# Three buffers for the halves of f and its scaled copy, with the transposes counted by slot

## The diff under test

`fp` gets three slots, chosen as those of `ft` are: slot 2 for the last group of an image, otherwise the parity of the group. ScalarE and GpSimd no longer wait for the transpose of the group before they write `fp`. The one semaphore `t_done` becomes three, one for each slot, and TensorE waits for the count of its own slot. To make room in SBUF, the raw convolution weights lie in slot 2 of `ft` and the squares in `wn`, both at the start of the program only.

```diff
--- before.py
+++ after.py
@@ -91,7 +91,7 @@
 
         f_pair = sb("f_pair", [P, TILES, 2, TILE])
 
-        fp = sb("fp", [P, 2, TILES * 2 * TILE], F16)
+        fp = sb("fp", [P, 3, 2, TILES * 2 * TILE], F16)
 
         ft = sb("ft", [P, 3, 2, TILES * CM], F16)
         o_hi = sb("o_hi", [P, 2, 2, BAND], F32R)
@@ -110,7 +110,8 @@
         tap_rows = [sb("tap_rows1", [P, K1, K1]), sb("tap_rows2", [P, K2, K2])]
         lines = [sb("lines1", [P, K1, WIN_COLS]), sb("lines2", [P, K2, WIN_COLS])]
         band_term = sb("band_term", [P, K1, WIN_COLS])
-        wconv_raw = sb("wconv_raw", [P, C])
+
+        wconv_raw = ft[:, 2, :, :].rearrange("p a m -> p (a m)")[:, 0:2 * C].bitcast(F32)
         wfuse_raw = sb("wfuse_raw", [P, 2, CM])
         wconv_t = sb("wconv_t", [P, CT, CM])
         wn_hi = sb("wn_hi", [P, CT, CM], F32R)
@@ -137,7 +138,8 @@
         bconv_scaled = sb("bconv_scaled", [P, 1])
         shift_pair = sb("shift_pair", [P, CT, 2])
         wn = sb("wn", [P, CT, CM])
-        wsq = sb("wsq", [P, C])
+
+        wsq = wn[:, :, :].rearrange("p t o -> p (t o)")
         wnorm2 = sb("wnorm2", [P, C // CPG])
         wnorm = sb("wnorm", [P, C // CPG])
         wreach = sb("wreach", [P, 1])
@@ -214,7 +216,7 @@
         gf_ready = sem("gf_ready")
         fh_ready = sem("fh_ready")
         fl_ready = sem("fl_ready")
-        t_done = sem("t_done")
+        t_done = [sem(f"t_done{k}") for k in range(3)]
         windows_read = sem("windows_read")
         sp_paced = sem("sp_paced")
         dve_paced = sem("dve_paced")
@@ -236,6 +238,10 @@
             j = j % GROUPS
             return 2 if j == GROUPS - 1 else j % 2
 
+        def turned(n, j):
+
+            return 16 * (n + 1) if j == GROUPS - 1 else 16 * (GROUPS // 2 * n + j // 2 + 1)
+
         def group_no(n, j):
             return GROUPS * n + j
 
@@ -265,7 +271,7 @@
                              x_chunks[n, :, :, j * CHUNK:(j + 1) * CHUNK]).then_inc(signal, 16)
 
             load(0, 0, first_loaded[0])
-            sp.dma_start(wconv_raw[:, :], w_conv).then_inc(params_loaded, 16)
+            sp.dma_start(wconv_raw, w_conv).then_inc(params_loaded, 16)
             sp.dma_start(wfuse_raw[:, :, :], w_fuse.rearrange("(h p) c -> p h c", p=P)).then_inc(params_loaded, 16)
             sp.dma_start(bconv[:, :], b_conv.rearrange("(p a) -> p a", a=1)).then_inc(params_loaded, 16)
             for h in range(2):
@@ -294,7 +300,7 @@
                     sp.wait_ge(windows_read, g - 1)
                     sp.sem_inc(sp_paced, 1)
                 sp.dma_start_transpose(ft[:, sl, :, :].rearrange("p a (q c) -> p (a q) c", c=CM),
-                                       fp[:, :, :].rearrange("p a m -> p (a m)")).then_inc(t_done, 16)
+                                       fp[:, sl, :, :].rearrange("p a m -> p (a m)")).then_inc(t_done[sl], 16)
 
             def store(k, loads=True, earlier=True):
 
@@ -373,11 +379,10 @@
                     pool.tensor_tensor(x_lo[:, s, t, 0:CHUNK], x_ring[:, t, bass.ds(at, CHUNK)],
                                        x_hi[:, s, t, 0:CHUNK].bitcast(F32), ALU.subtract).then_inc(xl_ready, 1)
 
-            def rest_of_f(g):
+            def rest_of_f(g, j):
+                s = small_slot(j)
                 pool.wait_ge(fh_ready, g + 1)
-                if not isinstance(g, int) or g > 0:
-                    pool.wait_ge(t_done, 16 * g)
-                pool.tensor_tensor(fp[:, 1, :], f_all, fp[:, 0, :], ALU.subtract).then_inc(fl_ready, 1)
+                pool.tensor_tensor(fp[:, s, 1, :], f_all, fp[:, s, 0, :], ALU.subtract).then_inc(fl_ready, 1)
 
             def split_shift(n):
 
@@ -412,7 +417,7 @@
                     else:
                         split_x(g, k, at)
                     if not final or j + CONV_LEAD < GROUPS:
-                        rest_of_f(group_no(n, j + CONV_LEAD))
+                        rest_of_f(group_no(n, j + CONV_LEAD), j + CONV_LEAD)
 
             split_x(0, 0, 0)
 
@@ -449,9 +454,9 @@
             split_x(1, 1, CHUNK)
             split_shift(0)
             rest_of_weights(0)
-            rest_of_f(0)
+            rest_of_f(0, 0)
             split_x(2, 2, 2 * CHUNK)
-            rest_of_f(1)
+            rest_of_f(1, 1)
             with pool.Fori(0, N - 1) as n:
                 image(n, False)
             image(N - 1, True)
@@ -499,11 +504,10 @@
                 nc.scalar.activation(f_pair[:, :, 1, :], f_pair[:, :, 0, :], ACT.Copy,
                                      scale=gain[:, 0:1]).then_inc(gf_ready, 1)
 
-            def round_f(g):
+            def round_f(g, j):
+
                 act.wait_ge(gf_ready, g + 1)
-                if not isinstance(g, int) or g > 0:
-                    act.wait_ge(t_done, 16 * g)
-                nc.scalar.activation(fp[:, 0, :], f_all, ACT.Copy).then_inc(fh_ready, 1)
+                nc.scalar.activation(fp[:, small_slot(j), 0, :], f_all, ACT.Copy).then_inc(fh_ready, 1)
 
             def round_band(b, to):
                 nc.scalar.activation(o_hi[:, :, to, :], band_columns(b), ACT.Copy,
@@ -534,7 +538,7 @@
                     make_gf(lead)
                     if j == NORM_FROM and not final:
                         round_weights(n + 1)
-                    round_f(lead)
+                    round_f(lead, j + CONV_LEAD)
 
             def image(n, final):
                 here, there = act.snap(slot(n)), act.snap(slot(n + 1))
@@ -553,12 +557,12 @@
             image_biases(0, 0)
             make_f(0)
             make_gf(0)
-            round_f(0)
+            round_f(0, 0)
             act.wait_ge(first_loaded[2], 16)
             round_x(2, 2 * CHUNK, range(CT))
             make_f(1)
             make_gf(1)
-            round_f(1)
+            round_f(1, 1)
             with act.Fori(0, N - 1) as n:
                 image(n, False)
             image(N - 1, True)
@@ -605,8 +609,8 @@
             nc.vector.tensor_copy(tap_half[0:TILE, :], tap_coef[0:TILE, 0, :])
             link(nc.vector.tensor_copy(tap_half[TILE:P, :], tap_coef[TILE:P, 1, :]))
 
-            link(nc.vector.tensor_tensor(wsq[:, :], wconv_raw[:, :], wconv_raw[:, :], ALU.mult))
-            nc.vector.tensor_reduce(wnorm2[:, :], wsq[:, :].rearrange("p (g e) -> p g e", e=CPG),
+            link(nc.vector.tensor_tensor(wsq, wconv_raw, wconv_raw, ALU.mult))
+            nc.vector.tensor_reduce(wnorm2[:, :], wsq.rearrange("p (g e) -> p g e", e=CPG),
                                     AX.X, ALU.add).then_inc(wnorm2_ready, 1)
             link(nc.vector.tensor_scalar(babs[:, :], bconv[:, :], -1.0, None, ALU.mult))
             link(nc.vector.tensor_tensor(babs[:, :], babs[:, :], bconv[:, :], ALU.max))
@@ -853,7 +857,7 @@
                 norm = j == NORM_FROM and not final
                 more = not (final and j + CONV_LEAD >= GROUPS)
                 lead = g + CONV_LEAD
-                pe.wait_ge(t_done, 16 * (g + 1))
+                pe.wait_ge(t_done[small_slot(j)], turned(n, j))
                 bands(even_v, -HALO, j).then_inc(even_done, 1)
                 bands(odd_v, BAND_ROWS - HALO, j, fresh=True).then_inc(odd_done, 1)
                 if more:
```

## What the kernel has to compute

```python
x: (32, 512, 56, 56) float32;  CM = 128;  K1 = 5;  K2 = 3;  P2 = 256
xn = (x - group_mean) / sqrt(group_var + 1e-5)                    # 32 groups
f  = relu(einsum('nchw,oc->nohw', xn, W_conv) + b_conv)
g  = relu(xn.mean((2, 3)) @ W_conv.T + b_conv)
kern1 = ((g * wk  + bk ) * wck  + bck ).reshape(N, CM, 5, 5)
kern2 = ((g * wk2 + bk2) * wck2 + bck2).reshape(N, CM, 3, 3)
o1 = depthwise(f, kern1, dil=1, pad=2);  o2 = depthwise(f, kern2, dil=2, pad=2)
y1 = W_fuse @ o1 + b_fuse;               y2 = W_fuse @ o2 + b_fuse
out = x + concatenate([y1, y2], channel)
```

## The kernel as it stood

| what | value |
|---|---|
| median of 3 executions | 1870.41 us (1869.85 to 1870.62) |
| profiled execution, its own time | 1874.72 us |
| its span | 1873.0 us |
| TensorE busy | 1748.1 us (93%) |
| GpSimd busy | 1425.3 us (76%) |
| VectorE busy | 1374.6 us (73%) |
| ScalarE busy | 1267.4 us (68%) |
| DMA engines, share of 16 engines' span | 93.8% |
| chain that ended last | DMA 42%, TensorE 29%, SPq 8%, GpSimd 6% |

### Its profile

The page is one execution under the profiler, slowest core; times in us unless marked ns, Lnnn a source line. Parts: engine busy times, 40 slices in busy tenths (PEclk is TensorE's granted clock), DMA queues, the critical chain, the costliest instruction groups (busy, mean ns, idle before and its releaser), DMA issues.

```text
span 1873.0 us, 57218 instructions
## 1 busy us (share of the span) xinstructions
PE 1748.1 (93%) x19630; PEld 1566.8 (84%) x19630; DVE 1374.6 (73%) x2392; ACT 1267.4 (68%) x2179; POOL 1425.3 (76%) x1325
## 2 busy tenths in 40 slices
PE   1899999999999999999999999999999999999997
PEld 1788888888888988888988888988888888888986
DVE  8577777777777777777777777777777777777754
ACT  1676666776676776676766666777677777667773
POOL 4677787887777877777877787777778777778783
PEclk9999999999999999999999999999999999999999
DMA  7699999999999999999999999999999999999976
GB/s 244 154 268 274 279 284 298 281 283 278 278 288 296 278 286 274 281 285 296 282 278 279 278 293 284 278 280 288 275 301 283 290 279 289 289 294 275 286 196 186
DMA packets 646003, 514.49 MB, mean 275 GB/s; under 512 B 416224, under 2 KB 645856, under 8 KB 645984
## 3 DMA queue, kind: packets, MB, share of 16 engines
q1 hardware_dynamic: 645984, 514.25, 93.8%
HBM read 205.92 MB, written 205.52 MB: 220 GB/s over the span
## 4 chain that ended last, share of the span: by engine, by line
DMA 42%; PE 29%; SPq 8%; issue 6%; POOL 6%; DVE 5%; ACT 2%; DVEq 0%; ACTq 0%; POOLq 0%
DMA x_ring<-in_x_dram 41%; SPq L309 4%; PE f_bank L781 3%; PE f_bank L782 3%; PE y_banks L781 3%; PE f_bank L783 3%; POOL fp L380 3%; PE y_banks L782 3%; PE y_banks L783 3%; POOL x_lo L373 3%; DVE stats L590 2%; PE even_bank L836 2%; PE even_bank L838 2%; PE even_bank L837 2%; SPq L296 2%
## 5 line engine op out<-in xcount | busy, mean ns | idle before, releaser
L373 POOL TENSOR_TENSOR x_lo<-x_ring,x_hi 128x448 fp32r<-128x448 f32 x896 | 926.9, 1068 | 257.3 <-ACT x_hi L485 257.0
L590 DVE BATCH_NORM_STATS2 stats<-x_ring 128x6 f32 (+1 forms) x896 | 512.4, 615 | 290.6 <-DMA x_ring<-in_x_dram 289.3
L718 DVE SCALAR_TENSOR_TENSOR x_ring<-y_banks,bfuse,x_ring 128x896 f32 (+3 forms) x512 | 516.2, 1018 | 103.5 <-PE y_banks L783 103.0
L380 POOL TENSOR_TENSOR fp<-f_pair,fp 128x896 f16<-128x896 f32 x224 | 424.9, 1897 | 109.6 <-ACT fp L506 109.1
L485 ACT ACTIVATE x_hi<-x_ring 128x448 fp32r (+1 forms) x896 | 444.4, 568 | 0.0
L836 PE MATMUL even_bank<-band_hi,ft 128*128 128x96 f16 (+3 forms) x3136 | 411.5, 203 | 6.1 <-DMA ft<-fp 6.1
L837 PE MATMUL even_bank<-band_lo,ft 128*128 128x96 f16 (+3 forms) x3136 | 410.0, 203 | 0.0
L838 PE MATMUL even_bank<-band_hi,ft 128*128 128x96 f16 (+3 forms) x3136 | 408.3, 202 | 0.0
L836 PEld LDWEIGHTS even_bank<-band_hi,ft 128*128 128x128 f16 x3136 | 298.3, 99 | 94.0 <-issue 85.5
L781 PE MATMUL f_bank<-x_hi,wn_hi 128*128 128x448 f32 (+1 forms) x896 | 356.9, 398 | 5.7 <-POOL wn_lo L399 4.4
L509 ACT ACTIVATE o_hi<-even_bank,o_scale 128x448 fp32r<-128x448 f32 x224 | 142.1, 635 | 314.6 <-PE even_bank L838 313.9
(11 more groups left out here) (107 smaller groups left out, 2567.7 us busy)
## 6 DMA issues: line engine op xcount, KB each, us to landing
x_ring<-in_x_dram SPq DMA_DIRECT2D x224, 896.0 KB, 6.4
out_dram<-x_ring SPq DMA_DIRECT2D x224, 896.0 KB, 4.7
ft<-fp SPq DMA_TRANSPOSE x224, 4.3
wconv_raw<-in_L_conv_W_conv_dram SPq DMA_DIRECT2D x1, 256.0 KB
wfuse_raw<-in_L_conv_W_fuse_dram SPq DMA_DIRECT2D x1, 128.0 KB
bfuse<-in_L_conv_b_fuse_dram SPq DMA_DIRECT2D x2, 0.5 KB
taps_row<-in_L_conv_wck_dram SPq DMA_DIRECT2D x2, 0.0 KB
taps_row<-in_L_conv_bck_dram SPq DMA_DIRECT2D x2, 0.0 KB
```

The costliest lines, as they stand in the source:

```text
L373: pool.tensor_tensor(x_lo[:, s, t, 0:CHUNK], x_ring[:, t, bass.ds(at, CHUNK)], x_hi[:, s, t, 0:CHUNK].bitcast(F32), ALU.subtract).then_inc ...
L380: pool.tensor_tensor(fp[:, 1, :], f_all, fp[:, 0, :], ALU.subtract).then_inc(fl_ready, 1)
L590: ins = nc.vector.bn_stats(stats[:, t, bass.ds(BN * k, BN)], x_ring[:, t, bass.ds(at, CHUNK)])
L718: ins = nc.vector.scalar_tensor_tensor(xs, y_halves[:, h, :, lo:hi], bfuse[:, h:h + 1], xs, ALU.add, ALU.add)
```

## On the chip

Slower: a run takes 1.9% more time than it did.

The changed kernel took 1906.56 us (median of 4, 1898.34 to 1910.94) against 1870.13 us before (median of 4, 1866.74 to 1870.62). The ratio is 1.0194, with a 95% interval of 1.0155 to 1.0232: slower by 36 us.

The account below looks back on a forecast made before the run. The prediction took TensorE, the DMA engines and a load loop of about 8 us as nearly equal bounds. From about 1870 us it took off 2 us, kept from at most 8, for 1868 us, between 1856 and 1878 us.

Parts of the forecast that it names:

- TensorE and the DMA run at almost the same pace: Ordinary groups: TensorE busy throughout a stretch of 8 us, DMA engines at 0.97 to 1.00 of it.
- a loop of loads of about 8 us: DMA queue: a load's 6.69 us to landing plus issue of store and load, left alone by the change.
- the 0.6 us a group that ScalarE waited: ScalarE's wait for the transpose, 74.5 us in 1000 us; transposes can be issued that much earlier.
- The gain: Next load 0.1 us earlier in 47 of 124 groups, 8 us at most; 2 us kept, the rest lost to bandwidth.
- The other side: Transpose beside the load, landing 0.1 us later in 224 groups: about 1892 us; chance 0.18 for slower by over 0.2%.
- a smaller dose: Delay of each load by the earlier transpose: held likelier to be under 0.1 us a group.
- the three counters and the dropped waits: Counters, and waits dropped by ScalarE and GpSimd: cost or save nothing that ends on TensorE.

Follow-up runs that it names:

- all three edits of it: Changed kernel with ScalarE's wait put back, 1879.52 us; with the transpose held until the last store landed, 1863.31 us; with the transpose issued last in each step, 2367.82 us.

## Afterwards

### Why the prediction was wrong

The main cause: with `fp` in three slots nothing ties a transpose to the pace of the transfers any more. The transposes are issued ever earlier behind a load, the load then lands later (6.68 us after its issue on average, 6.52 before), and the loop of loads, which sets the time, grows from 7.74 to 7.90 us a group. Two runs show it. With ScalarE's wait for the previous transpose put back alone, the kernel took 1879.5 us, 0.25% over the kernel before on that chip, in place of 1.9%. With both engines left free and only the issue of the transpose held until the last store had landed, it took 1863.3 us, 0.5% under the kernel before.

**What bounds the kernel.** The prediction said that TensorE and the DMA run at almost the same pace, and that a loop of loads of about 8 us stays. The loop is there, and it is the bound: the time between loads accounts for 35 of the 36 us. But the prediction said that the change leaves this loop alone, and that step failed. The loop contains the landing time of a load, and that went from a median of 6.4 to 6.6 us, with 6.8 us on average where the transpose came under 2.5 us behind the load. What the queue does from a load's landing to the next load's issue took 1.22 us in ordinary groups before and after, so all that the ordinary groups lost is in the landing.

**How far the transposes move.** The prediction took the 0.6 us a group that ScalarE waited as the distance by which a transpose comes earlier. This was a step that failed too, since the distance adds up from group to group. ScalarE's wait was what carried the pace of the transfers back to the halves of f: round 0.96, low half 1.9, transpose 4.7 until landing, in a loop of 7.9 us. Without it the distance from load to transpose shrank over the groups of one image, from 3.9 us to 1.6 us between 967.8 and 1001.5 us. 118 of 210 transposes came within 3.5 us of the load, where 14 did before.

**The gain.** The prediction held that in 47 of 124 groups something other than the load ended the store's wait, that an earlier transpose would bring the next load forward there, by 8 us in all at most, and kept 2 us of that. This step failed as well. It rested on a list of waits that names the load 77 times in those 124 groups; the queue's rows show the store issued 0.4 to 0.7 us behind the load's landing in every one of the 107 ordinary groups between 500 and 1500 us, so no earlier transpose could bring a load forward in them. The kernel with both engines free and the transpose held is 10.9 us faster than the kernel before (1874.2 to 1863.3 us), but not by that way: its transposes come later, 4.04 us behind their load on average where it was 3.78, and the load lands after 6.46 us in place of 6.52, which makes some 9 us over 180 groups. The next load's issue follows 0.03 us sooner, some 5 us; why, no run shows. The groups of the norm give 2 us back.

**The other side.** The prediction named the right mechanism there, an earlier transpose beside the load and a load that lands 0.1 us later in each of 224 groups, for 1892 us, and held a smaller dose likelier. The dose was 0.16 us in each ordinary group, 29 us. Another 0.21 us came in each group of the norm, 6 us, which the sum had not. In one such group the stall and what followed read so: TensorE was busy for 0.23 us of the first stretch of 2 us, and its granted clock then fell to 0.50, which is the lower of its two levels (1.2 and 2.4 GHz), and was back at 0.92 in the stretch behind that.

```profile
950.00:952.00 2.00, 0.23 (x2) 0.00 (x0) 1.95 (x6) 0.00 (x0) 1.63 (x1) 1.00 0.99 283
952.00:954.00 2.00, 1.57 (x22) 1.57 (x23) 1.60 (x5) 0.00 (x0) 0.17 (x1) 0.72 1.01 326
954.00:956.00 2.00, 2.00 (x26) 2.00 (x25) 0.69 (x1) 0.72 (x2) 0.59 (x4) 0.50 1.17 257
956.00:958.00 2.00, 2.00 (x10) 1.65 (x10) 1.41 (x5) 2.00 (x6) 0.67 (x1) 0.92 0.92 233
```

Between 100 and 1700 us, 62 of 800 stretches of 2 us had a clock under 0.9 in the changed kernel, 38 before, and 33 with the transpose held. That the lower clock follows from the longer stall, and what share of the 6 us it is, was not tested by itself.

**Why an early transpose earns nothing.** It does not overtake the load: the one issued at 1001.53, 1.6 us behind its load, landed 7.0 us later at 1008.5, the load at 1006.9. In the kernel before, the changed one and all three edits of it a transpose of an ordinary group landed 1.6 to 1.7 us behind its load on average, whether it was issued 0.7 or 4.0 us behind it. The Trainium skill, page "DMA: Bandwidth & Descriptors", section "Queues, rings and completion order", says that on each DMA engine the descriptors of one ring are consumed in the order in which they stand there; this landing order agrees. What an early transpose costs is bytes of the transfers under way: 0.42 MB moved from 2 to 4 us behind the load's issue with the transpose under 2.5 us behind, 0.53 MB before. These bytes are not lost to the transpose's own packets, as none of those moved until 5.0 us behind the load's issue in any run. The loss falls in the time in which the transpose is being issued. What in the issue slows the transfers, and why it hardly does so after about 3.5 us, stays open.

**Layout and counters.** The prediction gave the three counters and the dropped waits nothing. The run with ScalarE's wait back leaves 0.25% (0.08% to 0.42%) for the slots, addresses and counters together, about 5 us, with its cause open. Its transposes also came a little closer to their loads than before, 3.71 us behind on average in place of 3.78, and the kernel with the transpose held, with the same slots and counters, is faster than the kernel before.

### What to carry to other kernels

A wait that looks like lost time may be what keeps a transfer in its right place among others. Before taking it away, ask what paces that transfer afterwards, and look at the distance between issues in the queue, not only at the engines. If the buffers are freed, tie the issue itself to the queue's own progress, as the wait for the last store did here: the engines keep their freedom and the transfers their order.

### What the runs showed that was not expected

- The cost of a DMA transpose to the load ahead of it depends on when it is issued. Loads follow by 7.75 us with the transpose 3.5 us or more behind the load's issue in the kernel before, and by 8.03 us with it under 2.5 us behind in the changed one.
- The queue's own time in the issue of a transpose is not fixed. It was 1.3 us at the least, 4.45 us for the one issued 1.6 us behind its load, and 5.2 us on average with the transpose 0.7 us behind.
- A transfer can be slowed by the issue of another one whose packets do not move yet. The loads under an early transpose lost their time 2 to 4 us behind their issue, and the transpose's packets moved from 5.0 us on.
- The share of time that the DMA engines are busy hid all this. It was 93.8% before and 93.4% after, while the same bytes took 36 us longer.
